# First use of each weight straight from a casting transfer, in a fused attention and feed-forward kernel on eight cores

**Profiler page.** How to read it: one execution, slowest core, us unless ns; L and a number is a source line. 1 busy time by engine, 2 the same in 40 slices (tenths; PEclk the granted TensorE clock), 3 DMA queues, 4 the chain that set the end, 5 groups by cost and what they waited for, 6 DMA issues and landing times.

```text
span 3423.5 us, 58058 instructions; the slowest of 8 cores (3415.0 to 3423.5 us)
## 1 busy us (share of the span) xinstructions
PE 3149.4 (92%) x19328; PEld 1524.5 (45%) x19328; DVE 1577.9 (46%) x2884; ACT 1199.1 (35%) x2111; POOL 107.5 (3%) x192
## 2 busy tenths in 40 slices
PE   0136999999999999999999999999999999999998
PEld 0012444444444444444444444445444444444443
DVE  1013545364554536365454536455453636535353
ACT  0112424243342425343342424334242534334241
POOL 0000000000000000000000000000000000000000
PEclk9967999999999999999999999999999999999999
DMA  9998465555547455554646555454645555454452
GB/s 126 153 143 192 132 200 161 173 191 160 176 136 231 133 178 186 164 181 141 212 136 197 167 176 189 148 186 137 221 142 176 185 164 174 142 199 133 140 171 96
DMA packets 185948, 569.01 MB, mean 166 GB/s; under 512 B 20608, under 2 KB 20608, under 8 KB 168320
## 3 DMA queue, kind: packets, MB, share of 16 engines
q1 hardware_dynamic: 158144, 441.55, 41.0%
q0 software_dynamic: 27520, 123.74, 14.9%
HBM read 558.92 MB, written 60.82 MB: 181 GB/s over the span
## 4 chain that ended last, share of the span: by engine, by line
PE 90%; another core or an unknown queue 5%; DMA 3%; DVE 1%; issue 0%; ACT 0%; DVEq 0%; POOL 0%; ACTq 0%; SPq 0%; POOLq 0%
PE psB L270 39%; PE psA L241 19%; PE psB L360 10%; PE psA L360 9%; PE psA L339 6%; PE psA L296 2%; PE psA L315 2%; PE psA L255 2%; DMA WA<-wvT_s 1%; DMA WD<-wdT_s 1%; DMA WA<-wkT_s 1%; PE psA L326 1%; PE psB L228 1%; DVE STAT L566 0%
## 5 line engine op out<-in xcount | busy, mean ns | idle before, releaser
L270 PE MATMUL psB<-XN,WGU 128*128 128x512 bf16 x6144 | 1389.1, 379 | 0.0
L270 PEld LDWEIGHTS psB<-XN,WGU 128*128 128x128 bf16 x6144 | 582.7, 98 | 671.2
L241 PE MATMUL psA<-WA,XN 128*128 128x512 bf16 x3072 | 682.0, 383 | 100.2 <-DMA WA<-wqT_s 40.5
L634 DVE SCALAR_TENSOR_TENSOR HID<-TH,psB 128x512 bf16<-128x512 f32 x384 | 264.1, 688 | 565.4 <-ACT TH L477 559.3
L241 PEld LDWEIGHTS psA<-WA,XN 128*128 128x128 bf16 x3072 | 301.3, 99 | 475.4 <-issue 126.7
L477 ACT ACTIVATE TH<-psB 128x512 f32<-128x512 f32 x384 | 232.2, 605 | 584.1 <-PE psB L270 583.7
L628 DVE TENSOR_TENSOR HID<-psB,HID 128x512 bf16<-128x512 f32 x384 | 264.7, 689 | 217.0 <-PE psB L270 203.2
L490 ACT ACTIVATE PT<-psA 128x512 bf16<-128x512 f32 x496 | 256.1, 604 | 95.0 <-PE psA L296 94.7
L436 ACT ACTIVATE SQ<-psA 128x512 f32<-128x512 f32 x256 | 152.3, 595 | 253.9 <-PE psA L241 229.8
L594 DVE TENSOR_REDUCE STAT<-SQ 128x8 f32<-128x512 f32 x256 | 175.0, 684 | 129.3 <-ACT SQ L436 121.6
L339 PE MATMUL psA<-WA,AOF 128*128 128x512 bf16 x1024 | 231.4, 379 | 0.0
(11 more groups left out here) (52 smaller groups left out, 1932.0 us busy)
## 6 DMA issues: line engine op xcount, KB each, us to landing
WGU<-wgT_s SPq DMA_DIRECT2D x384, 256.0 KB, 2.7
WGU<-wuT_s SPq DMA_DIRECT2D x384, 256.0 KB, 2.7
WD<-wdT_s SPq DMA_DIRECT2D x96, 512.0 KB, 5.7
WA<-wdT_s SPq DMA_DIRECT2D x96, 512.0 KB, 5.0
WA<-wvT_s SPq DMA_DIRECT2D x32, 1024.0 KB, 8.1
WA<-wkT_s SPq DMA_DIRECT2D x32, 1024.0 KB, 8.2
XE<-x POOLq DMA_DIRECT2D x16, 2048.0 KB, 13.9
WA<-wqT_s SPq DMA_DIRECT2D x32, 1024.0 KB, 5.9
```

What stands on the lines that cost most here:

```text
L241: i = t.matmul(bank(tc), XN[g % 2][:, 512 * dc + 128 * tc:512 * dc + 128 * tc + 128], WA[slot][:, 512 * dc:512 * dc + 512], start=(dc == 0 ...
L270: i = t.matmul(bank(b), w[:, 128 * dc:128 * dc + 128], XN[g % 2][:, 512 * dc:512 * dc + 512], start=(dc == 0), stop=(dc == DCN - 1))
L634: v.scalar_tensor_tensor(hid, TH[:, o:o + 512], 1.0, bank(4 + hc % 2), ALU.add, ALU.mult).then_inc(gt_done, 1)
```

**Starting point.**

| what | value |
| --- | --- |
| time, median of 3 runs | 3432.96 us (3430.74 to 3490.35) |
| profiled execution, its own time | 3425.0 us |
| span of its slowest core | 3423.5 us |
| PE busy | 3149.4 us (92%) |
| DVE busy | 1577.9 us (46%) |
| ACT busy | 1199.1 us (35%) |
| hardware queue (SyncE's) | 441.55 MB, 41.0% of the 16 engines' span |
| software queue (GpSimd's) | 123.74 MB, 14.9% |

**Reference program.**

```python
x = L0_attn_x                                   # (32, 2048, 1024) float32
xn = _layernorm(x, axis=-1)
q, k, v = l2norm(xn @ Wq.T), l2norm(xn @ Wk.T), xn @ Wv.T      # 16 heads of 64
attn = softmax(q @ k.T - |rel| * slope_h, masked to 0 <= rel < 128)  # rel = key - query
s = (attn @ v) @ Wo.T                           # weights of attention: float32, 1024 x 1024
gate, up = xn @ (w_gate / 127).T, xn @ (w_up / 127).T          # int32 weights, 3072 x 1024
g = silu((silu(gate) * up) @ (w_down / 127).T)                 # int32, 1024 x 3072
return x + s * g
```

**Modification.** The transfers that cast go from the weight in DRAM straight into the SBUF slot in which it is first used, in the order in which TensorE needs them. SyncE stores each slot from there to the scratch, and from the second use on the loads from the scratch stay as they were. v and k weights of tile 0 stay in their four slots (v in `WA[0]` and `WA[1]`, k in a part of `HID` that is not yet in use) and serve tile 1's v and k as well, so these are not loaded for tile 1. x of tile 0 is loaded ahead of all casts, x of tile 1 goes into `XE` beside it, and the transposes of tile 1 come after the v projection of tile 0. A slot is cast into again only when TensorE has used what it holds and the store of it has landed.

```diff
+        def first_wa(kind, eh):
+            if kind == "k":
+                return HID[:, 8192 - 4096 * eh:12288 - 4096 * eh]
+            if kind == "q":
+                return WA[2 - 2 * eh][:, :]
+            return WA[eh][:, :]
...
             def project(kind, g, eh):
-                slot, load_n = wa_n(kind, g, eh)
-                t.wait_ge(wa_ld[slot], 16 * load_n)
+                if g == 0 or (g == 1 and kind != "q"):
+                    w = first_wa(kind, eh)
+                    t.wait_ge(wa_cast["w" + kind, eh], 16)
+                else:
+                    slot, load_n = wa_n(kind, g, eh)
+                    w = WA[slot][:, :]
+                    t.wait_ge(wa_ld[slot], 16 * load_n)
...
             xn_transpose(0)
-            xn_transpose(1)
             t.wait_ge(ones_done, 2)
             project("v", 0, 0)
             project("v", 0, 1)
+            xn_transpose(1)
             project("k", 0, 0)
...
         def sp_program(s):
+            def store_wa(kind, eh):
+                nm = "w" + kind
+                s.wait_ge(wa_cast[nm, eh], 16)
+                s.dma_start(wT[nm][eh], first_wa(kind, eh)).then_inc(wa_st[nm, eh], 16)
+
+            def store_gu(j):
+                s.wait_ge(gu_cast[j % 8], 16 * (j // 8 + 1))
+                s.dma_start(wT[("wg", "wu")[j % 2]][j // 2], WGU[j % 8][:, :]
+                            ).then_inc(gu_st[j % 8], 16)
+
+            def store_wd(j):
+                s.wait_ge(wd_cast[j % 4], 16 * (j // 4 + 1))
+                s.dma_start(wT["wd"][j], wd_slot(j)).then_inc(wd_st[j % 4], 16)
...
+            load_x(0, XL, x0_ld)
             s.dma_start(IDT[:, :], id_in).then_inc(id_ld, 16)
+            load_x(1, XE, x1_ld)
+            store_wa("v", 0)
+            store_wa("v", 1)
+            store_wa("k", 0)
+            store_wa("k", 1)
             s.wait_ge(ln_ap, 4)
-            s.dma_start(XL[:, :].rearrange("p (tc d) -> p tc d", tc=TCN), x_rows(1)
-                        ).then_inc(x0_ld, 16)
-            load_wa("v", 0, 0)
-            load_wa("v", 0, 1)
-            load_wa("k", 0, 0)
...
+            load_x(2, XL, x0_ld)
...
+            store_wa("q", 0)
+            for j in range(8):
+                store_gu(j)
+            store_wa("q", 1)
+            store_wa("o", 1)
+            store_wa("o", 0)
+            for j in range(8, HALVES):
+                store_gu(j)
+                if j == 31:
+                    for d in range(4):
+                        store_wd(d)
...
         def gp_program(gp):
...
-            def cast_wa(nm):
+            def cast_wa(kind, eh):
+                gp.dma_start(first_wa(kind, eh), w_in["w" + kind][eh]
+                             ).then_inc(wa_cast["w" + kind, eh], 16)
+
+            def cast_gu(j):
+                if j >= 8:
+                    gp.wait_ge(up_done if j % 2 else ga_done, (j - 8) // 2 + 1)
+                    gp.wait_ge(gu_st[j % 8], 16 * (j // 8))
+                gp.dma_start(WGU[j % 8][:, :], w_in[("wg", "wu")[j % 2]][j // 2]
+                             ).then_inc(gu_cast[j % 8], 16)
+
+            def cast_wd(j):
+                if j in (2, 3):
+                    gp.wait_ge(pj_done, pj_n("q", 0, 0, 3) + 1)
+                    gp.wait_ge(wa_st["wq", 0], 16)
+                if j >= 4:
+                    gp.wait_ge(dn_done, j - 3)
+                    gp.wait_ge(wd_st[j % 4], 16 * (j // 4))
+                gp.dma_start(wd_slot(j), w_in["wd"][j]).then_inc(wd_cast[j % 4], 16)
+
+            gp.wait_ge(x0_ld, 16)
+            for kind in ("v", "k"):
                 for eh in range(2):
...
+                    cast_wa(kind, eh)
+            cast_wa("q", 0)
+            for j in range(8):
+                cast_gu(j)
+            gp.wait_ge(pj_done, pj_n("v", 1, 0, 3) + 1)
+            gp.wait_ge(wa_st["wv", 0], 16)
+            cast_wa("q", 1)
+            gp.wait_ge(pj_done, pj_n("v", 1, 1, 3) + 1)
+            gp.wait_ge(wa_st["wv", 1], 16)
+            cast_wa("o", 1)
+            gp.wait_ge(pj_done, pj_n("q", 0, 1, 3) + 1)
+            gp.wait_ge(wa_st["wq", 1], 16)
+            cast_wa("o", 0)
+            for j in range(8, HALVES):
+                cast_gu(j)
+                if j == 31:
+                    for d in range(4):
+                        cast_wd(d)
+            load_x(3)
+            for d in range(4, 12):
+                cast_wd(d)
```

More of the change, by code:

```diff
@@ L80, in wa_n @@
     if kind == "q":
-        return (2, 2 * g + 2) if eh == 0 else (0, 3 * g + (4 if g < LAST else 3))
+        return (2, 2 * g - 1) if eh == 0 else (0, 3 * g - (1 if g < LAST else 2))
     if kind == "o":
-        return (0, 3 * g + (5 if g < LAST else 4)) if eh == 0 else (1, 3 * g + (4 if g < LAST else 2))
+        return (0, 3 * g - (0 if g < LAST else 1)) if eh == 0 else (1, 3 * g - (0 if g < LAST else 2))
     if kind == "v":
[L85 to L88, removed]
+        return eh, 3 * g - 5
+    return (1, 3 * g - 4) if eh == 0 else (2, 2 * g - 2)
 def two_keys(g, qb):
@@ L192, in build_nc @@
         wa_cast = {(nm, eh): mk(f"{nm}{eh}_cast") for nm in ATTN_W for eh in range(2)}
-        gu_cast = {(nm, i): mk(f"{nm}{i}_cast") for nm in ("wg", "wu") for i in range(8)}
-        wd_cast = [mk(f"wd{i}_cast") for i in range(6)]
+        gu_cast = [mk(f"gu_cast{i}") for i in range(8)]
+        wd_cast = [mk(f"wd_cast{i}") for i in range(4)]
+        wa_st = {(nm, eh): mk(f"{nm}{eh}_st") for nm in ATTN_W for eh in range(2)}
+        gu_st = [mk(f"gu_st{i}") for i in range(8)]
+        wd_st = [mk(f"wd_st{i}") for i in range(4)]
+        x1_ld, xe0_ld = mk("x1_ld"), mk("xe0_ld")
         out_st = mk("out_st")
@@ L242, in project @@
                                      XN[g % 2][:, 512 * dc + 128 * tc:512 * dc + 128 * tc + 128],
-                                     WA[slot][:, 512 * dc:512 * dc + 512],
+                                     w[:, 512 * dc:512 * dc + 512],
                                      start=(dc == 0), stop=(dc == DCN - 1))
@@ L265, in ffn_half @@
                 b = 4 + 2 * is_up + hc % 2
-                t.wait_ge(gu_ld[i_ld % 8], 16 * (i_ld // 8 + 1))
+                if g == 0:
+                    t.wait_ge(gu_cast[j % 8], 16 * (j // 8 + 1))
+                else:
+                    t.wait_ge(gu_ld[i_ld % 8], 16 * (i_ld // 8 - 5))
                 take(b)
@@ L333, in attend @@
                 for half in range(2):
-                    slot, load_n = wa_n("o", g, half)
-                    if qb == 0:
+                    if g == 0 and qb == 0:
+                        t.wait_ge(wa_cast["wo", half], 16)
+                    elif qb == 0:
+                        slot, load_n = wa_n("o", g, half)
                         t.wait_ge(wa_ld[slot], 16 * load_n)
@@ L339, in attend @@
                         i = t.matmul(bank(2 + half), AOF[:, 128 * ec:128 * ec + 128],
-                                     WA[slot][:, 512 * ec:512 * ec + 512],
+                                     WA[half][:, 512 * ec:512 * ec + 512],
                                      start=(ec == 0), stop=(ec == DCN - 1))
@@ L354, in down @@
                         t.wait_ge(hid_done, HCN * g + 4 * j + 4)
-                    t.wait_ge(wd_ld[d % 4], 16 * (d // 4 + 1))
+                    if g == 0:
+                        t.wait_ge(wd_cast[d % 4], 16 * (d // 4 + 1))
+                    else:
+                        t.wait_ge(wd_ld[d % 4], 16 * (d // 4 - 2))
                     w = wd_slot(d)
@@ L517, in act_program @@
             a.wait_ge(cst_done, 2)
-            for g in range(2):
-                ln_root(g)
-                xn_evict(g)
+            ln_root(0)
+            xn_evict(0)
+            ln_root(1)
             v_evict(0)
+            xn_evict(1)
             a.activation(st(DUMMY), CST[:, 0:1], AF.Sqrt)
@@ L557, in ln_stats @@
             def ln_stats(g):
-                if g < 2:
-                    v.wait_ge(x0_ld, 16 * (g + 1))
+                if g == 1:
+                    v.wait_ge(x1_ld, 16)
+                elif g < 3:
+                    v.wait_ge(x0_ld, 16 if g == 0 else 32)
                 else:
-                    v.wait_ge(x_ld, 16 * (g - 1))
+                    v.wait_ge(x_ld, 16 * (g - 2))
                 if g > 0:
@@ L565, in ln_stats @@
                 for i in range(8):
-                    v.bn_stats(st(BN0 + 6 * i, 6), XL[:, 512 * i:512 * i + 512]
+                    v.bn_stats(st(BN0 + 6 * i, 6),
+                               (XE if g == 1 else XL)[:, 512 * i:512 * i + 512]
                                ).then_inc(bn_done, 1)
@@ L581, in ln_apply @@
                     v.wait_ge(at_done, 4 * (g - 2) + tc + 1)
-                v.tensor_scalar(TM[:, 1024 * tc:1024 * tc + 1024], XL[:, 1024 * tc:1024 * tc + 1024],
+                v.tensor_scalar(TM[:, 1024 * tc:1024 * tc + 1024],
+                                (XE if g == 1 else XL)[:, 1024 * tc:1024 * tc + 1024],
                                 st(MV0 + 2 * tc), st(RSTD0 + tc), ALU.subtract, ALU.mult
```

(73 more changed lines are left out.)

**Outcome.** Run time went down by 4.9%.

| | before | changed |
| --- | --- | --- |
| median | 3431.85 us of 4 runs (3430.35 to 3490.35) | 3268.81 us of 4 runs (3255.84 to 3629.78) |
| profiled execution, its own time | 3425.0 us | 3256.86 us |
| span of its slowest core | 3423.5 us | 3255.0 us |
| PE busy | 3149.4 us | 3150.6 us |

The ratio to the kernel before is 0.9514, with a 95% interval from 0.9447 to 0.958. In some executions the cores of one die ran at a lower clock and some per cent longer; medians are of all runs, but ratios and traces leave these out, so that cores 0 to 3 alone count for the kernel with added traffic, two runs for the paced one and one run for the one with v and k loaded again.

What follows compares the result with a forecast made beforehand. The DMA engines bound the start: casts 235, stores 87, x and mask table 37 make 359 us; with start 5 and gaps 20 to 30, tile 0 ends near 390, not 490: 3433 - 100 = 3333 us, range 3270 to 3395.

Steps and rivals of the forecast that it cites:

- Only the end of tile 0 counts: From tile 1 on TensorE sets the pace, so the gain is how much earlier tile 0 ends: 100 us.
- The DMA bounds the start, and stays the bound: Start of the kernel: DMA engines busy 0.98 of the first 50 us, TensorE for none; they stay nearly full after the change.
- a gain near 170 us as an extreme: Tile 0: if casts into SBUF cost less, the bound falls at best to its PE work, gaining near 170 us.
- A cast costs 8.6 us per MB: Weight casts at the start: at the price of the first 50 us, all 27.3 MB take about 235 us.
- Stores, x and mask table, 124 us: Hardware queue during tile 0, at 3.2 us per MB: stores 87 us; x, its copy and mask table 37 us.
- A start of 5 us and gaps of 20 to 30 us from slots that wait for TensorE, store and cast: Tile 0: time added to about 360 us of DMA work, so that tile 0 ends at about 390 us.
- The rival: Casts into SBUF by rows of 2 to 8 KB take twice as long per MB: about 3565 us; slower by over 2%, chance 0.06.

Runs made afterwards that it cites:

- the paced one: Changed kernel with casts sent through the scratch again, gate and up cast j waiting for TensorE's use of j - 16: 3351.69 and 3355.97 us, ratio 0.9793.

**Why the prediction was right in direction and too small in size.**

The main cause of the gain: at the start the kernel is bound by its 16 DMA engines, and the change makes them finish the work of tile 0 in 319 us of DMA time, nearly without a gap, where it took 395 us of DMA time spread over 490. Nearly all of the lower DMA time comes with the path: a cast into SBUF and the store behind it cost less than a cast to DRAM and the load behind it. Tile 0 ends 169.7 us earlier, the span is 168.5 us shorter, and later tiles keep their distance of 196.2 us. With only the path through the scratch put back (cast to DRAM, then load; the casts don't wait for TensorE) the kernel took 3350.88 us, 93 us more by the ratios, at exactly the same packets and MB: 73 us of it are DMA time, 41 on the casting queue and 31 on the other, and 20 are time in which the DMA engines stood idle. That is the largest single part of the gain. With 12.6 MB of traffic added that nobody waits for, 65.6 us of DMA time on core 0, tile 0 ended 71.2 us later: the DMA engines are the bound.

Point by point:

- "Only the end of tile 0 counts" was right: 169.7 us there, 168.5 us of span.
- "The DMA bounds the start, and stays the bound" was right. TensorE was busy for 243 us of the 320, so its own work was not yet the limit. The forecast allowed a gain near 170 us as an extreme, if a cast into SBUF costs less, with TensorE's work as the bound of tile 0. The condition was right and the amount came, but with the DMA still the bound; that the amount agrees is luck, since with TensorE alone as the bound 243 us of work would have let tile 0 end well before 320.
- "A cast costs 8.6 us per MB", taken from casts from DRAM to DRAM, was the step that failed most. Into SBUF all of them took an estimated 187 us in place of 235: the casting queue's 197 us, less 9 us for its 3.15 MB of x and output at the 3.0 us per MB of the other queue, over 27.3 MB 6.9 us per MB. In single stretches it was 6.3 to 7.3. This isn't from smaller packets: casts by rows from DRAM to DRAM took 9.0 us per MB in one stretch, and 8.4 (the same estimate) in the whole of tile 0 of the kernel with the scratch path put back. Nor is it from the traffic beside them: with the other queue at 20 and 22% of the engines, a cast took 6.3 us per MB into SBUF and 8.1 into DRAM. So the destination makes the difference; what in the DMA engines or the DRAM does it stays open.
- "Stores, x and mask table, 124 us" was right in its sum, 122 us, but by errors that cancel. The price was 3.0 us per MB and not 3.2; 4.2 MB of loads for tile 1 that run before tile 0 ends were left out; and 2.1 MB of x counted here went by the casting queue.
- "A start of 5 us and gaps of 20 to 30 us from slots that wait for TensorE, store and cast" was wrong: 320 us less 319 leaves 1 us, and the slices of 20 us with a DMA share below 1 hold about 9. The chain does run through cast, store and cast of one slot, but with several slots in flight the engines stay full. These 30 us and the 48 us of the casts are a little more than the whole difference between 390 us forecast for the end of tile 0 and 320 measured; the x and output on the casting queue, 9 us, go the other way.
- The rival, that rows would make casts twice as dear, did not come: 6.9 us per MB.

How the rest divides: rows in place of blocks, alone, gave a ratio of 0.9908, about 32 us. Between that kernel and the one with the scratch path but all else of the change lie 0.9908 - 0.9785, about 42 us, for the order at the start and the kept v and k weights. By the ends of tile 0 (490.0, 461.2, 413.3, 320.3 us) the three steps are 29, 48 and 93 us. In the changed kernel, loading v and k again cost 6 to 12 us in one run, and dropping the wait for x of tile 0 cost 4 to 8 us. So more than half of the 42 us should be the order of the casts and of tile 1's x and transposes. That was not isolated and stays open. The parts are steps of one path of kernels, and in another order they could come out otherwise; x first alone, on the kernel before, gave nothing (0.999).

**What to carry to other kernels.**

Where the DMA engines are full at the start, count DMA time per byte and path, not bytes: a first use that is fed by the cast itself, with the store behind it, was cheaper on both queues than cast, then load. Take the price of a transfer from one with the same source and destination; a price read from DRAM to DRAM was 25% too high for DRAM to SBUF (8.6 against an estimated 6.9 us per MB). And a wait that ends earlier is worth nothing while the next one hangs on the same full engines: with x of tile 0 loaded ahead of the casts, and nothing else changed, it landed 48 us earlier without a gain of even 0.3%.

**What the runs showed of the hardware.**

- A casting transfer took an estimated 6.9 us per MB of bf16 from DRAM to SBUF (6.3 to 7.3 in single stretches) and 8.0 to 9.0 from DRAM to DRAM by rows; whole blocks took 8.6. The hardware queue's 40.93 MB took 122 us when they were mostly stores from SBUF, and 154 us for the same number of packets when they were mostly loads beside casts that write DRAM. Plain copies of 12.5 MB from DRAM to DRAM by rows of 2 KB added 70.5 us to that queue, 5.7 us per MB. So both casts and plain copies cost more engine time with DRAM at both ends; why was not tried. The loads have one end in SBUF, and in tiles without casts that queue took 3.1 us per MB (43.7% of 400 us for 55.58 MB, from 1000 us on, kernel before): what made them dear at the start, 3.8 us per MB, should be what ran beside them, which was not tried by itself.
- Casts of contiguous blocks held an engine for 2.4 us per packet, and loads beside them got as many packets, of 0.4 us each (288 to 288 in 50 us). 2 MB of x that had landed in 10 us alone then took over 100 us.
- TensorE's granted clock was 0.50 of its 2.4 GHz, which is 1.2 GHz, in the stretches in which it did nothing, in the kernel before with x of tile 0 loaded ahead of the casts (50 to 100 us and 250 to 300 us), and 1.00 from 350 us on. In tile 0 of the changed kernel the mean was 0.92. TensorE had 77 us to spare there, but some of the slow work lies on the chain: after a wait of 15.7 us for q weights, 32 matmuls took 9.5 us, and in a later step at full clock 6.9. What the clock cost in all was not measured.
